# Cross-attention with two key sets on one core: heads dealt out as three blocks of five neighbours, a wait for each block, and the maxima in one transfer ahead of the third block

## The chip, the cores and the metric

The kernel runs on one core of a Trainium2 chip. The metric is the device time of one execution in microseconds (us), smaller is better. The kernel before takes 516.85 us, the median of 3 runs (515.02 to 517.22).

## What is computed

For 2 batches of 2048 tokens with 576 channels in 16 heads of 36 channels, the reference is, cut to what matters:

```python
q = _heads(lin(hidden_states, Wq), HEADS)
k, v = _heads(lin(enc, Wk), HEADS), _heads(lin(enc, Wv), HEADS)
kv, vv = _heads(lin(vip, Wk_vip), HEADS), _heads(lin(vip, Wv_vip), HEADS)
out = _sdpa(q, k, v)          # softmax(q k / sqrt(36)) v over 120 keys
vip_out = _sdpa(q, kv, vv)    # the same over 8 other keys
return lin(out, Wo) + lin(vip_out, Wo_vip) + residual
```

Inputs and results are 32-bit floats.

## The kernel before, in words

**Tiles.** The tokens are worked through in 16 units of 256 tokens: 8 steps `j`, and in each one unit of either batch `b`. Each 32-bit operand of TensorE is split into a high part and a low rest, and the products of high with high, high with low and low with high are summed, so most matmuls come in threes.

**One unit** has these stages. `queries` (L498) makes the queries in five chunks `c` of 117 or 108 channels. ScalarE copies each chunk out of PSUM as `q_hi` (L1002), VectorE makes the rest `q_lo` (L1170). A chunk holds three whole heads one below the other (parts `a` = 0, 1, 2 of 36 rows) and, in chunks 0 to 3, nine channels of head 15. `guide` (L525) makes rough scores from the high parts, VectorE reduces them to negated maxima (`maximum`, L1173), `turn_max` (L550) turns these over, ScalarE and VectorE split them into `nm_hi` (L1009) and `nm_lo` (L1190), each 32 rows of the tile `rows`. `scores` (L560) makes the scores of two heads at a time, eight times a unit, from `k_pack` and `q_pack`, 112 rows deep: 108 rows are the query high, high again, and low, and rows 108 to 111 are the maxima, so that the matmul subtracts them. ScalarE does two exponentials on each pair (L1016, L1017), GpSimd the low rest of it (L891), `values` (L573) the products with the values. The results go to `o_raw` (`keep` L1026, `add_low` L1196). Then they are rearranged into `o_all` by transfers, divided by the sums of the exponentials (spread over the rows by `spread`, L592), split, and multiplied with the output weights (`output`, L639).

**Packing.** SyncE issues every transfer (L307 to L493), in one order written out by hand. For each unit `pack_last` (L315) brings head 15 into `q_pack` by three transfers, `pack` (L328) brings part `a`, five heads, by two transfers (360 KB and 180 KB, SBUF to SBUF), and `bring_max` (L340) brings `nm_hi` into rows 108 and 109 and `nm_lo` into rows 110 and 111 by one transfer each. In `unit` (L398) the order for the next unit is: `pack_last`, the first rearrangement of the present unit (`bring_heads` 0), `pack` 0, 1, 2, `bring_max`, and then for the present unit `bring_heads` 1, `bring_vip` 0, `bring_heads` 2, `bring_sums` (L348: the sums of the exponentials into `r_sum`), `bring_vip` 1, `bring_heads` 3, `bring_tails`, the store of the unit before, and the load of x.

**Software pipeline.** While unit u does its scores and values, TensorE makes the queries and rough scores of unit u+1 and the output of unit u-1. The order on each engine is written by hand (TensorE L675, GpSimd L935, ScalarE L1069, VectorE L1274), and every engine works in order. TensorE's unit begins: queries chunk 0 of the next unit, scores 0, scores 1, queries 1 and 2, scores 2, values 0, guide 0, values 1, spread 0 and 1 of the unit before, scores 3. Scores 0 waits for all six transfers of `pack` (semaphore `packed[b]`) and both of `bring_max` (L563 to L565). ScalarE's unit begins with the copy `q_hi` of chunk 0 of the next unit, which overwrites what `pack` reads, and so waits until all six transfers have landed (L1001); behind it stand exponentials 0 and 1, `q_hi` 1, and `split_inverse` (L1035). VectorE's begins: `q_lo` 0, `invert` (L1204: the reciprocals, waits for `bring_sums`), `q_lo` 1, `low_inverse` (L1210). Spread 0 waits for `low_inverse`.

**Which head is where.** Chunk c, part a holds head 3c+a, in slot (c+1) mod 5; so part 0 of `q_pack` holds heads 3, 6, ... mixed over all pairs, and `scores` finds head h with `place_of(h)`. The first pair of scores needs parts 0 and 1, and every part is needed within the first two pairs.

Of the kernel before, what the change touches and what calls it, by code (L numbers as in the profile page):

```python
# [24 lines left out]
F32R = mybir.dt.float32r  # L25
# [5 lines left out]
HEADS = 16  # L31
P = 128
TOK = 256
BLK = TOK // P
BATCHES = 2
PARTS = 3
PACK = 4
CHUNKS = 5
# [4 lines left out]
def channel_order(head_dim):  # L43


    order, sizes = [], []
    for c in range(CHUNKS):
        rows = [head_dim * (PARTS * c + a) + d for a in range(PARTS) for d in range(head_dim)]
        if c < SHARED:
            rows += [head_dim * (HEADS - 1) + SHARED * r + c for r in range(head_dim // SHARED)]  # L50
        order += rows
        sizes.append(len(rows))
    return order, sizes


def slot(c):

    return (c + 1) % CHUNKS


def place_of(h):

    return CHUNKS * (h % PARTS) + slot(h // PARTS) if h < HEADS - 1 else h


def output_order(head_dim):
# [5 lines left out]
def build(nc, dram, out):  # L72
    D = dram["wk"].shape[0]
    S = dram["x"].shape[1]
    PAIRED = 2
    HD = D // HEADS
# [13 lines left out]
    QROWS = 3 * HD + 4  # L90
    MAXROW = 3 * HD
# [16 lines left out]
    def words(ap):  # L108

        return ap.bitcast(F32)  # L110

    with ExitStack() as ctx:
        def sem(name):
            return ctx.enter_context(nc.semaphore(name))
# [3 lines left out]
        def over(name, place, shape, dt=F32):  # L118

            return nc.alloc_sbuf_tensor_at(name, shape, dt, offset=place)  # L120

        def room(shape):

            place = top[0]
            top[0] += -(-4 * int(np.prod(shape[1:])) // 32) * 32
            return place

        def sb(name, shape, dt=F32):
            return over(name, room(shape), shape, dt)
# [15 lines left out]
        k_pack = sb("k_pack", [QROWS, BATCHES, HEADS, KEYS], F32R)  # L145
# [9 lines left out]
        q_pack = sb("q_pack", [WIDE, BATCHES, HEADS, TOK], F32R)  # L155
# [3 lines left out]
        rows = sb("rows", [P, TOK])  # L159
        r_inv, r_sum = rows[0:32], rows[32:64]  # L160
        nm_hi, nm_lo = rows[64:96].bitcast(F32R), rows[96:128].bitcast(F32R)
        r_pair = sb("r_pair", [P, TOK], F32R)

        p_hi = sb("p_hi", [P, RING, 2, TOK], F32R)
# [50 lines left out]
                             "wqhi_rdy", "wqlo_rdy", "wohi_rdy", "wolo_rdy", "wqlo_last"))  # L215

        kpacked = [sem(f"kpacked{b}") for b in range(BATCHES)]
        packed = [sem(f"packed{b}") for b in range(BATCHES)]
        last_packed = [sem(f"last_packed{b}") for b in range(BATCHES)]
        max_in = [sem(f"max_in{b}") for b in range(BATCHES)]  # L220
        otlo_rdy = [sem(f"otlo_rdy{i}") for i in range(TURNS)]
# [11 lines left out]
        def ps(name, shape):  # L233
            return ctx.enter_context(nc.psum_tensor(name, shape, F32))


        s_bank = [ps(f"s_bank{i}", [P, 2, TOK]) for i in range(2)]
# [19 lines left out]
        SMALLS = 5  # L257
        KPACKS = 2 * PARTS + 3 + 1
        LOADS = 2
        PACKS = 2 * PARTS  # L260
        LOROW = PAIRED * HD
        MAXES = 2
        JOBS = CHUNKS * BLK
        XPARTS = 3
        REPACKS = 16 * (FULL + 1 + BATCHES)
# [5 lines left out]
        def reach(eng, s, count):  # L271

            if not (isinstance(count, int) and count <= 0):
                eng.wait_ge(s, count)
# [33 lines left out]
        def _(sp):  # L308
# [19 lines left out]
            def pack(j, b, a):  # L328

                u = BATCHES * j + b  # L330
                if a == 0:
                    sp.wait_ge(qhi_rdy, CHUNKS * (u + 1))
                    sp.wait_ge(qlo_rdy, CHUNKS * (u + 1))
                high, low = (words(q[a * HD:(a + 1) * HD]).rearrange("p c n -> p (c n)") for q in (q_hi, q_lo))
                heads = slice(a * CHUNKS, (a + 1) * CHUNKS)
                sp.dma_start(words(q_pack[0:LOROW, b, heads, :]).rearrange("p h n -> p (h n)"),  # L336
                             high[:, None, :].to_broadcast([HD, PAIRED, CHUNKS * TOK])).then_inc(packed[b], 16)
                sp.dma_start(words(q_pack[LOROW:MAXROW, b, heads, :]).rearrange("p h n -> p (h n)"), low).then_inc(packed[b], 16)  # L338

            def bring_max(j, b):  # L340

                u = BATCHES * j + b
                sp.wait_ge(nmhi_rdy, u + 1)
                sp.dma_start(words(q_pack[MAXROW:MAXROW + 2, b, :, :]), words(nm_hi)).then_inc(max_in[b], 16)  # L344
                sp.wait_ge(nmlo_rdy, u + 1)
                sp.dma_start(words(q_pack[MAXROW + 2:MAXROW + 4, b, :, :]), words(nm_lo)).then_inc(max_in[b], 16)

            def bring_sums(j, b):  # L348

# [48 lines left out]
            def unit(j, b, last):  # L398
                u = BATCHES * j + b
                nj, nb = next_unit(j, b)  # L400
                more = not (last and b == 1)
                if not last:
                    sp.wait_ge(xlo_rdy, XPARTS * (u + 2))
                    load_x(j + 1, b)
                if has_last(j, b):
                    load_residual(*last_unit(j, b))
                if more:
                    pack_last(nj, nb)
                bring_heads(j, b, 0)
                if more:  # L410
                    for a in range(PARTS):
                        pack(nj, nb, a)
                    bring_max(nj, nb)
                if not more:
                    bring_early_sums()
                bring_heads(j, b, 1)
                bring_vip(j, b, 0)
                bring_heads(j, b, 2)
                bring_sums(j, b)
                bring_vip(j, b, 1)  # L420
                bring_heads(j, b, 3)
                bring_tails(j, b)
                if has_last(j, b):
                    store(*last_unit(j, b))
# [6 lines left out]
            def pack_keys(b):  # L431

                for a in range(PARTS):
                    heads = slice(a * CHUNKS, (a + 1) * CHUNKS)
                    sp.dma_start(words(k_pack[LOROW:MAXROW, b, heads]).rearrange("p h k -> p (h k)"),
                                 words(k_hi[a * HD:(a + 1) * HD, b]).rearrange("p c k -> p (c k)")).then_inc(kpacked[b], 16)
                sp.wait_ge(klo_rdy, 1)
                for a in range(PARTS):
                    heads = slice(a * CHUNKS, (a + 1) * CHUNKS)
                    sp.dma_start(words(k_pack[0:LOROW, b, heads]).rearrange("p h k -> p (h k)"),  # L440
                                 words(k_split[a * HD:(a + 1) * HD, :, b]).rearrange("p t c k -> p t (c k)")).then_inc(kpacked[b], 16)
                for row, part in ((0, k_hi), (HD, k_lo), (LOROW, k_hi)):
                    sp.dma_start(words(k_pack[row:row + HD, b, HEADS - 1]),
                                 words(part[PARTS * HD:PARTS * HD + LASTR, b, 1:CHUNKS])).then_inc(kpacked[b], 16)
                sp.wait_ge(marks_rdy, 1)
                sp.dma_start(words(k_pack[MAXROW:MAXROW + 4, b]),
                             words(marks[:])[:, None, :].to_broadcast([4, HEADS, KEYS])).then_inc(kpacked[b], 16)

            for kk in range(KC):
                rows_in, at = size(kk), kk * P  # L450
# [19 lines left out]
            sp.wait_ge(khi_rdy, 1)  # L470
            pack_keys(0)
            pack_last(0, 0)
            for part in range(PARTS):
                pack(0, 0, part)
            bring_max(0, 0)
            pack_keys(1)
            sp.wait_ge(pick_rdy, 1)
            sp.wait_ge(kdiag0_rdy, PARTS)
# [8 lines left out]
            for t in range(BLK):  # L487
                for n in range(2):
                    sp.wait_ge(y_rdy, 4 * (BATCHES * STEPS - 1) + 2 * t + n + 1)
                    cols = slice(n * HALF, (n + 1) * HALF)  # L490
                    at = slice(t * D + n * HALF, t * D + (n + 1) * HALF)
# [5 lines left out]
        def _(pe):  # L497
# [62 lines left out]
            def scores(j, b, k):  # L560

                u = BATCHES * j + b
                if k == 0:  # L563
                    pe.wait_ge(packed[b], 16 * PACKS * (j + 1))
                    pe.wait_ge(max_in[b], 16 * MAXES * (j + 1))  # L565
                reach(pe, phi_rdy, PAIRS * u + k - 1)
                for a in range(2):
                    at = place_of(2 * k + a)
                    mm = pe.matmul(s_bank[k % 2][:, a, :], k_pack[:, b, at, :], q_pack[0:QROWS, b, at, :],  # L569
                                   start=True, stop=True)  # L570
                mm.then_inc(s_ps, 1)

# [413 lines left out]
        def _(act):  # L986
# [7 lines left out]
            def queries(j, b, c):  # L994

                u = BATCHES * j + b
                act.wait_ge(q_ps, CHUNKS * u + c + 1)
                if c == 0:
                    reach(act, guide_ps, JOBS * u)

                    reach(act, packed[1 - b], 16 * PACKS * (j + b))  # L1001
                nc.scalar.copy(q_hi[0:SIZES[c], slot(c), :], q_bank[QUERY_AT[is_first(j, b)][c]][0:SIZES[c], 0:TOK]).then_inc(qhi_rdy, 1)  # L1002

            def split_max(j, b):

                u = BATCHES * j + b
                act.wait_ge(nmt_ps, u + 1)
                reach(act, max_in[1 - b], 16 * MAXES * (j + b))
                nc.scalar.copy(nm_hi, s_bank[0][0:2 * HEADS, 0, :]).then_inc(nmhi_rdy, 1)  # L1009
# [516 lines left out]
```

## Time and profile before

| | us |
|---|---|
| median of 3 runs (lowest, highest) | 516.85 (515.02, 517.22) |
| the profiled execution, whole time | 518.78 |
| its span, first to last instruction | 517.0 |
| TensorE matmuls busy | 477.2 (92%), 3460 matmuls |
| VectorE busy | 354.3 (69%) |
| ScalarE busy | 291.9 (56%) |
| GpSimd busy | 287.8 (56%) |

The profile is one execution. Busy is the time in which an engine works; PE is TensorE, PEld its weight loads, DVE VectorE, ACT ScalarE, POOL GpSimd, SPq SyncE issuing transfers. The end of a matmul is modelled, so a busy TensorE isn't TensorE at its peak, but its idle time is real. A transfer's issue ends long before its data land; a view names a transfer as releaser where its landing ended a wait. PEclk is the granted clock of TensorE as a share of 2.4 GHz. The first 85 us or so are the preparation of the keys, the values and the weights with the first unit; then come 14 even units, and the last one.

### The profile page before, as it was taken

Reading aid. Unit: us, or ns where it says so; the run is one execution under the profiler, and the core shown is the slowest. Engines: PE = TensorE matmul, PEld = TensorE weight load, DVE = VectorE, ACT = ScalarE, POOL = GpSimd, SP = SyncE. Lnnn points to the kernel's source line nnn. Section 1 sums busy time; section 2 is a strip of 40 time slices with the busy share of each in tenths; the row PEclk is TensorE's granted clock in tenths of the full one; section 3 lists DMA queues with packets and bytes.
Section 4 is the critical chain, followed back from the end, with each engine's and each line's share of the span. In section 5 each row is a group of like instructions: output and inputs, shape, how many; then the busy total and the mean of one; then the engine's idle time right before and its main releaser. Section 6 shows DMA issues by size and latency. Waiting matters only on the chain.

```text
span 517.0 us, 10967 instructions
## 1 busy us (share of the span) xinstructions
PE 477.2 (92%) x3460; PEld 448.9 (87%) x3460; DVE 354.3 (69%) x746; ACT 291.9 (56%) x586; POOL 287.8 (56%) x249
## 2 busy tenths in 40 slices
PE   6999988999999899989898999999898999996797
PEld 5485676998999899989898999989898999896687
DVE  0445357877878686869595968778686869596673
ACT  0412375847566575838483838475665748473730
POOL 2372493756657392928373757557483938371521
PEclk9979989999999999999999999999999999999699
DMA  8995265456565656565655656565655555546223
GB/s 250 356 291 143 75 193 147 130 152 184 149 190 147 162 161 163 157 156 155 164 164 136 182 146 175 154 182 143 170 164 154 160 146 175 150 118 167 75 49 137
DMA packets 34826, 83.65 MB, mean 162 GB/s; under 512 B 4874, under 2 KB 20974, under 8 KB 34038
## 3 DMA queue, kind: packets, MB, share of 16 engines
q1 hardware_dynamic: 34806, 83.40, 58.0%
q8 instruction: 11, 0.18, 0.1%
q14 instruction: 9, 0.07, 0.0%
HBM read 30.68 MB, written 9.44 MB: 78 GB/s over the span
## 4 chain that ended last, share of the span: by engine, by line
PE 55%; SPq 16%; DMA 11%; DVE 6%; issue 5%; ACT 3%; POOL 2%; DVEq 0%; ACTq 0%; POOLq 0%
PE q_bank L521 20%; PE o_bank L671 13%; PE v_bank L581 8%; SPq L336 7%; DMA q_pack<-rows 7%; PE s_bank L569 5%; PE q_bank L540 4%; SPq L338 3%; DMA raw_q<-in_wq_rest 2%; SPq L325 2%; SPq L344 2%; PE o_bank L605 2%; DVE o_raw L1196 1%; DMA q_pack<-q_lo 1%; PE v_bank L796 1%
## 5 line engine op out<-in xcount | busy, mean ns | idle before, releaser
L891 POOL TENSOR_TENSOR p_lo<-p_raw,p_hi 128x512 fp32r<-128x512 f32 x128 | 164.3, 1294 | 158.8 <-ACT p_hi L1017 155.0
L521 PE MATMUL q_bank<-x_hi,wq_hi 128*117 128x256 f32 (+1 forms) x400 | 115.4, 290 | 0.8 <-DVE wq_lo L1386 0.4
L521 PE MATMUL q_bank<-x_hi,wq_lo 128*117 128x256 f32 (+1 forms) x400 | 110.5, 285 | 0.0
L1026 ACT COPY o_raw<-v_bank 46x512 f32<-46x512 f32 x128 | 72.7, 579 | 62.8 <-PE v_bank L581 62.3
L1196 DVE TENSOR_TENSOR o_raw<-v_bank,o_raw 36x512 f32<-36x512 f32 x128 | 88.6, 693 | 16.9 <-ACT o_raw L1026 13.5
L1183 DVE TENSOR_REDUCE neg_max<-q_bank 128x3 f32<-128x360 f32 (+1 forms) x160 | 88.6, 554 | 13.5 <-PE q_bank L540 9.3
L1016 ACT ACTIVATE p_raw<-s_bank 128x512 f32<-128x512 f32 x128 | 76.6, 598 | 34.0 <-PE s_bank L569 27.0
L521 PE MATMUL q_bank<-x_lo,wq_hi 128*117 128x256 f32 (+1 forms) x320 | 91.3, 285 | 0.0
L671 PE MATMUL o_bank<-wo_hi,ot_hi 128*128 128x288 f32 x300 | 90.7, 302 | 0.6 <-DVE ot_hi L1263 0.6
L671 PE MATMUL o_bank<-wo_lo,ot_hi 128*128 128x288 f32 x300 | 87.0, 296 | 0.0
L1017 ACT ACTIVATE p_hi<-s_bank 128x512 fp32r<-128x512 f32 x128 | 76.0, 594 | 0.0
L521 PEld LDWEIGHTS q_bank<-x_hi,wq_hi 128*117 128x117 f32 (+1 forms) x400 | 72.8, 182 | 3.6 <-DVE wq_lo L1386 1.2
L581 PE MATMUL v_bank<-p_hi,v_st 128*100 128x256 f32 x256 | 69.3, 292 | 6.8 <-POOL p_lo L891 4.3
L521 PEld LDWEIGHTS q_bank<-x_hi,wq_lo 128*117 128x117 f32 (+1 forms) x400 | 72.7, 182 | 0.0
L671 PE MATMUL o_bank<-wo_hi,ot_lo 128*128 128x288 f32 x240 | 71.1, 296 | 0.0
L569 PE MATMUL s_bank<-q_pack,k_pack 112*128 112x256 f32 x256 | 51.1, 292 | 19.4 <-issue 10.8
L1002 ACT CAST q_hi<-q_bank 117x256 fp32r<-117x256 f32 (+1 forms) x80 | 30.3, 379 | 68.1 <-PE q_bank L521 68.0
L581 PE MATMUL v_bank<-p_lo,v_st 128*100 128x256 f32 x256 | 67.6, 286 | 0.0
L1170 DVE TENSOR_TENSOR q_lo<-q_bank,q_hi 117x256 fp32r<-117x256 f32 (+1 forms) x80 | 34.0, 425 | 43.7 <-ACT q_hi L1002 42.7
L569 PEld LDWEIGHTS s_bank<-q_pack,k_pack 112*128 112x128 f32 x256 | 41.2, 195 | 22.5 <-issue 22.5
L880 POOL TENSOR_TENSOR x_lo<-x_raw,x_hi 128x512 fp32r<-128x512 f32 x32 | 41.1, 1287 | 32.6 <-ACT x_hi L992 23.1
L521 PEld LDWEIGHTS q_bank<-x_lo,wq_hi 128*117 128x117 f32 (+1 forms) x320 | 58.4, 182 | 0.0
(154 smaller groups left out, 903.8 us busy)
## 6 DMA issues: line engine op xcount, KB each, us to landing
q_pack<-q_hi SPq DMA_DIRECT2D x48, 360.0 KB
x_raw<-in_xt SPq DMA_DIRECT2D x16, 640.0 KB, 6.8
resid<-in_x SPq DMA_DIRECT2D x16, 576.0 KB, 4.6
q_pack<-q_lo SPq DMA_DIRECT2D x48, 180.0 KB
out<-resid SPq DMA_DIRECT2D x15, 576.0 KB, 5.5
o_all<-o_raw SPq DMA_DIRECT2D x64, 128.0 KB, 2.6
o_all<-o_raw SPq DMA_DIRECT2D x48, 64.0 KB
raw_a<-in_wk SPq DMA_DIRECT2D x4, 288.0 KB, 4.6
```

The lines of the kernel that those rows point to most:

```text
L336: sp.dma_start(words(q_pack[0:LOROW, b, heads, :]).rearrange("p h n -> p (h n)"), high[:, None, :].to_broadcast([HD, PAIRED, CHUNKS * TOK] ...
L521: mm = pe.matmul(bank[0:m, 0:TOK], w[0:k, kk, at:at + m], x[0:k, kk, :], start=(n == 0), stop=(n == len(terms) - 1))
L569: mm = pe.matmul(s_bank[k % 2][:, a, :], k_pack[:, b, at, :], q_pack[0:QROWS, b, at, :], start=True, stop=True)
L581: mm = pe.matmul(v_bank[k % 2][0:VC, a, :], v_st[:, b, h, :], p[:, k % RING, a, :], start=(p is p_hi), stop=(p is p_lo))
L671: mm = pe.matmul(out_bank[t, False][n][:, 0:HALF], o, w, start=(i == 0), stop=(i == len(terms) - 1))
L880: nc.gpsimd.tensor_tensor(x_lo[:, c], x_raw[:, c], x_hi[:, c], ALU.subtract).then_inc(xlo_rdy, 1)
L891: nc.gpsimd.tensor_tensor(p_lo[:, k % RING], p_raw[:, k % RING], p_hi[:, k % RING], ALU.subtract).then_inc(plo_rdy, 1)
L1016: nc.scalar.activation(p_raw[:, k % RING], s_bank[k % 2][:], ACT.Exp, scale=SCALE)
L1017: nc.scalar.activation(p_hi[:, k % RING], s_bank[k % 2][:], ACT.Exp, scale=SCALE).then_inc(phi_rdy, 1)
L1026: nc.scalar.copy(o_raw[:, 2 * k:2 * k + 2, :], v_bank[k % 2][0:KEPT]).then_inc(kept, 1)
L1183: nc.vector.reduce_max(neg_max[:, t, 0, to], bank[:, :, 0:ENC], AX.X, negate=True)
L1196: nc.vector.tensor_tensor(o_raw[0:HD, 2 * k:2 * k + 2, :], v_bank[k % 2][LO_AT:VC], o_raw[0:HD, 2 * k:2 * k + 2, :], ALU.add).then_inc(add ...
```

## The change

The channels are ordered anew: chunk c, part a now holds head 5a + slot(c), so that part 0 of `q_pack` is heads 0 to 4, part 1 heads 5 to 9, part 2 heads 10 to 14, and head h stands at place h (`place_of` goes). The weights are laid out in the new order ahead of the launch, so the matmuls, copies and reductions keep their number and shapes. The one semaphore for the packing of a batch becomes one for each part. Scores 0 waits for the maxima and part 0, scores 2 (heads 4 and 5) for part 1, scores 5 (heads 10 and 11) for part 2. The two transfers of maxima, 32 KB each, become one of 64 KB that waits for both `nm_hi` and `nm_lo`. In SyncE's order this transfer, and its waits, stand between part 1 and part 2. ScalarE's copy of chunk 0 still waits for all three parts, now by three waits.

```diff
-        rows = [head_dim * (PARTS * c + a) + d for a in range(PARTS) for d in range(head_dim)]
+        rows = [head_dim * (CHUNKS * a + slot(c)) + d for a in range(PARTS) for d in range(head_dim)]
...
-def place_of(h):
...
+        nm_both = rows[64:128].bitcast(F32R)
...
-        packed = [sem(f"packed{b}") for b in range(BATCHES)]
+        packed = [[sem(f"packed{a}{b}") for b in range(BATCHES)] for a in range(PARTS)]
...
-        PACKS = 2 * PARTS
+        PACKS = 2
...
-        MAXES = 2
+        MAXES = 1
...
                 sp.wait_ge(nmhi_rdy, u + 1)
-                sp.dma_start(words(q_pack[MAXROW:MAXROW + 2, b, :, :]), words(nm_hi)).then_inc(max_in[b], 16)
                 sp.wait_ge(nmlo_rdy, u + 1)
-                sp.dma_start(words(q_pack[MAXROW + 2:MAXROW + 4, b, :, :]), words(nm_lo)).then_inc(max_in[b], 16)
+                sp.dma_start(words(q_pack[MAXROW:MAXROW + 4, b, :, :]), words(nm_both)).then_inc(max_in[b], 16)
...
-                    for a in range(PARTS):
-                        pack(nj, nb, a)
+                    pack(nj, nb, 0)
+                    pack(nj, nb, 1)
                     bring_max(nj, nb)
-                if not more:
+                    pack(nj, nb, 2)
+                else:
                     bring_early_sums()
...
-            for part in range(PARTS):
-                pack(0, 0, part)
+            pack(0, 0, 0)
+            pack(0, 0, 1)
             bring_max(0, 0)
+            pack(0, 0, 2)
             pack_keys(1)
...
                 if k == 0:
-                    pe.wait_ge(packed[b], 16 * PACKS * (j + 1))
                     pe.wait_ge(max_in[b], 16 * MAXES * (j + 1))
+                for a in range(PARTS):
+                    if a * CHUNKS // 2 == k:
+                        pe.wait_ge(packed[a][b], 16 * PACKS * (j + 1))
                 reach(pe, phi_rdy, PAIRS * u + k - 1)
                 for a in range(2):
-                    at = place_of(2 * k + a)
-                    mm = pe.matmul(s_bank[k % 2][:, a, :], k_pack[:, b, at, :], q_pack[0:QROWS, b, at, :],
+                    h = 2 * k + a
+                    mm = pe.matmul(s_bank[k % 2][:, a, :], k_pack[:, b, h, :], q_pack[0:QROWS, b, h, :],
                                    start=True, stop=True)
...
-                    reach(act, packed[1 - b], 16 * PACKS * (j + b))
+                    for a in range(PARTS):
+                        reach(act, packed[a][1 - b], 16 * PACKS * (j + b))
```

## Rows read from the trace of the kernel before

**Rows 1.** The page, busy time by engine
```profile
PE 477.2 (92%) x3460; PEld 448.9 (87%) x3460; DVE 354.3 (69%) x746; ACT 291.9 (56%) x586; POOL 287.8 (56%) x249
```
**Rows 2.** Waits: who waited for whom, us in total, times, longest
```profile
PE s_bank L569 <- issue: 10.8, 9, 2.1
...
PE s_bank L569 <- DMA q_pack<-rows: 8.6, 7, 1.5
```
**Rows 3.** Timeline of TensorE, first scores of units: start, duration [idle before <-releaser]
```profile
90.10 0.71 PE L569 MATMUL s_bank<-q_pack,k_pack 112*128 112x256 f32 x4 [1.59 <-issue]
...
282.69 0.73 PE L569 MATMUL s_bank<-q_pack,k_pack 112*128 112x256 f32 x4 [1.35 <-DMA q_pack<-rows]
...
447.79 0.71 PE L569 MATMUL s_bank<-q_pack,k_pack 112*128 112x256 f32 x4 [1.28 <-issue]
...
475.35 0.73 PE L569 MATMUL s_bank<-q_pack,k_pack 112*128 112x256 f32 x4 [2.07 <-issue]
```
**Rows 4.** Timeline of SyncE's transfer issues in one unit
```profile
267.43 0.84 SPq L336 DMA_DIRECT2D q_pack<-q_hi  x1
268.31 0.76 SPq L338 DMA_DIRECT2D q_pack<-q_lo  x1
269.12 2.87 SPq L336 DMA_DIRECT2D q_pack<-q_hi  x1
272.04 1.11 SPq L338 DMA_DIRECT2D q_pack<-q_lo  x1
273.19 1.11 SPq L336 DMA_DIRECT2D q_pack<-q_hi  x1
274.35 0.92 SPq L338 DMA_DIRECT2D q_pack<-q_lo  x1
275.31 1.63 SPq L344 DMA_DIRECT2D q_pack<-rows  x1
277.00 1.12 SPq L346 DMA_DIRECT2D q_pack<-rows  x1
278.25 0.62 SPq L362 DMA_DIRECT2D o_all<-o_raw  x1
...
280.58 0.66 SPq L353 DMA_DIRECT2D rows<-o_raw  x1
```
**Rows 5.** Timeline of VectorE, the same unit
```profile
274.96 0.42 DVE L1190 TENSOR_TENSOR rows<-s_bank,rows 32x256 fp32r<-32x256 f32 x1 [0.62 <-ACT rows L1009]
...
284.19 1.74 DVE L1204 RECIPROCAL rows<-rows 32x256 f32<-32x256 f32 x1 [1.82 <-DMA rows<-o_raw]
...
286.48 0.82 DVE L1210 TENSOR_TENSOR r_pair<-rows,r_pair 32x256 fp32r<-32x256 f32 x1
```
**Rows 6.** Timeline of TensorE, spread 0 and 1 of two units
```profile
260.28 0.64 PE L605 MATMUL o_bank<-r_pair,pick 128*128 128x256 f32 x4
...
287.94 0.64 PE L605 MATMUL o_bank<-r_pair,pick 128*128 128x256 f32 x4
```
**Rows 7.** Windows: busy us, then PEclk, DMA share, GB/s
```profile
268.00:271.50 3.50, 3.50 (x28) 3.49 (x27) 3.38 (x10) 2.82 (x6) 2.79 (x3) 1.00 0.70 174
271.50:272.50 1.00, 1.00 (x10) 1.00 (x9) 0.78 (x5) 0.00 (x0) 1.00 (x2) 1.00 0.17 41
```
**Rows 8.** Timeline of ScalarE, the same unit
```profile
281.53 0.37 ACT L1002 CAST q_hi<-q_bank 117x256 fp32r<-117x256 f32 x1 [3.51 <-PE q_bank L521]
283.31 0.60 ACT L1016 ACTIVATE p_raw<-s_bank 128x512 f32<-128x512 f32 x1 [1.40 <-PE s_bank L569]
```
**Rows 9.** Timeline of SyncE, maxima of the first and the last unit
```profile
54.48 0.69 SPq L344 DMA_DIRECT2D q_pack<-rows  x1
...
468.55 0.96 SPq L344 DMA_DIRECT2D q_pack<-rows  x1
```
**Rows 10.** Timelines of SyncE and VectorE: the quickest transfer of sums
```profile
418.92 0.66 SPq L353 DMA_DIRECT2D rows<-o_raw  x1
...
421.92 1.74 DVE L1204 RECIPROCAL rows<-rows 32x256 f32<-32x256 f32 x1 [1.52 <-DMA rows<-o_raw]
```

More of the change, by code:

```diff
@@ L58, in slot @@
     return (c + 1) % CHUNKS
-def place_of(h):
-    return CHUNKS * (h % PARTS) + slot(h // PARTS) if h < HEADS - 1 else h
 def output_order(head_dim):
@@ L336, in pack @@
                 sp.dma_start(words(q_pack[0:LOROW, b, heads, :]).rearrange("p h n -> p (h n)"),
-                             high[:, None, :].to_broadcast([HD, PAIRED, CHUNKS * TOK])).then_inc(packed[b], 16)
-                sp.dma_start(words(q_pack[LOROW:MAXROW, b, heads, :]).rearrange("p h n -> p (h n)"), low).then_inc(packed[b], 16)
+                             high[:, None, :].to_broadcast([HD, PAIRED, CHUNKS * TOK])).then_inc(packed[a][b], 16)
+                sp.dma_start(words(q_pack[LOROW:MAXROW, b, heads, :]).rearrange("p h n -> p (h n)"), low).then_inc(packed[a][b], 16)
             def bring_max(j, b):
```

## The prediction

> **What bounds the kernel now.** I read the busy times first: TensorE is busy 92% of the span [rows 1], so a change that touches only transfers can win at most TensorE's idle time. The waits say where that is: 10.8 + 8.6 = 19.4 us of it stand before the scores matmuls, in 16 places [rows 2], one a unit; 2.07 us of this are in the last unit [rows 3]. The other 17.3 us lie almost wholly in the 14 even units, 1.2 us each. From the scores at 90.10 to those at 447.79 are 13 periods, 27.5 us each [rows 3]; without the wait a period would be 26.3 us.
>
> What the wait is for is seen in one unit. SyncE issues the six packing transfers from 267.43 to 275.27, then the maxima until 278.12 [rows 4]; the scores start at 282.69, released by the maxima after 1.35 us of idling [rows 3], so TensorE was there at 281.34. The maxima's low part was ready at 275.38 (274.96 + 0.42) [rows 5]. So the maxima are not late in the making; they are last in a line of transfers, and what they wait behind is the packing.
>
> Next comes what is nearly late. The sums of the exponentials are issued at 280.58 [rows 4], VectorE inverts them at 284.19 after idling 1.82 us for them, and `low_inverse` ends at 287.30 (286.48 + 0.82) [rows 5]. Spread 0 needs that, and starts at 287.94 [rows 6]. That slack of 0.64 us is the number that decides here: TensorE can be moved ahead by 0.64 us in a unit before spread 0 waits for the sums, unless these move too.
>
> **The change part by part.**
>
> *Heads in new places.* Matmuls, copies and reductions keep number and shape; no cost. The added waits (TensorE 2, ScalarE 2 a unit) are on semaphores that are mostly long reached; I cost them at nothing, hidden by the work already queued on both engines.
>
> *The maxima ahead of part 2, in one transfer.* It can be issued when the low part is ready, at 275.4. Its issue takes between 0.69 and 0.96 us [rows 9] (the first is one with nothing before it, the second one that came 0.6 us after part 2 in the last unit). From issue to use, the present second transfer took 5.69 us (277.00 to 282.69) [rows 3, 4]; the quickest small transfer, of sums, took 3.00 us (418.92 to 421.92) [rows 10]. So the maxima are there between 278.4 and 281.1, before TensorE at 281.34. The wait of 1.2 us is gone at either end: 14 x 1.2 = 16.8 us that TensorE could win.
>
> On the pages: by the Trainium skill, DMA: Bandwidth & Descriptors, section on why a DMA increments its semaphore by 16, a transfer runs on as many of the 16 engines as divide the outermost sizes of both sides, so 2 for each transfer now and 4 for the new one, which halves the rows an engine has to move. No row here shows single engines; the landing could by this only come earlier, and the sum stays.
>
> *Part 2 behind the maxima.* SyncE now stands idle from 273.15 to 275.4 and then issues maxima and part 2. Part 2 costs 1.11 + 0.92 us as now, or 0.84 + 0.76 as part 0 [rows 4]. SyncE is through at 275.4 + 0.96 + 2.03 + 0.1 for the gaps = 278.5, or at 275.4 + 0.69 + 1.60 + 0.1 = 277.8; now it is at 278.25. One transfer fewer thus pays for the idling: between 0.45 us earlier and 0.25 later, I take 0.
>
> But what follows part 2 on the queue is `bring_heads` 1, `bring_vip` 0, `bring_heads` 2 and the sums, and now they come right behind 540 KB. That is the unknown cost. A transfer issued right behind a part is held: part 1's first takes 2.87 us where part 0's takes 0.84, so +2.0; the small transfer of maxima behind part 2 takes 1.63 where it takes 0.69 alone, so +0.9 [rows 4, 9]. Bounds for `bring_heads` 1 are 0 and +2.0; I take +0.9, since it is a small transfer right behind a part's second, as that one is. A later issue isn't a landing later by as much: the sums now take 3.61 us from issue to use (280.58 to 284.19) [rows 4, 5] and can do it in 3.00 [rows 10], so 0.6 are absorbed. The sums land 0.3 us later. Spread 0 can then be moved ahead by 0.64 - 0.3 = 0.34 us instead of 1.2: 14 x 0.34 = 4.8 us. The rest of the wait stands again, before spread 0 or before guide 0, whose `q_lo` 1 is queued behind `invert` on VectorE.
>
> *ScalarE behind part 2.* The copy `q_hi` 0 starts at 281.53 [rows 8] and needs part 2 landed; the exponentials are queued behind it, on them GpSimd and values 0 and 1. Part 0's data keep the DMA engines at 0.70 from 268.0 to 271.5, and they stand at 0.17 after that [rows 7], so a part takes 3.5 us, from 0.6 us after its first issue. Part 2's, issued at 276.2, are through at 280.3 and seen as landed between 281.5 and 282.9 (the latter: its last issue at 277.2 and the 5.7 us of the maxima). The present exponentials start at 283.31; with TensorE 0.34 us ahead they would be due at 282.97. The copy ends at 281.9 to 283.3. I take nothing, and up to 0.3 us a unit for the range.
>
> *The first unit.* Part 2 moves from long before the maxima (54.48) [rows 9] to behind them, and so lands some 6 to 7 us later, at about 61, where ScalarE's first copy and exponential 0 wait for it. GpSimd's other work covers about as much there; I take 0.5 us lost, bounds 0 and 2.
>
> *The last unit.* No copy of queries stands in ScalarE's way and the inverse is made behind exponential 2, so the 2.07 us of waiting [rows 3] go nearly whole: 1.9 us.
>
> The sum: 4.8 + 1.9 - 0.5 = 6.2 us. The profiled execution took 518.78 us and becomes 512.6; the median is 1.9 us below the profiled one, so 510.7, which I round to 510.5.
>
> **The rivals.**
>
> *The whole wait is won.* If the queue is clear by then (the maxima's landing is off the path, SyncE is at `bring_heads` 1 by 277.8 and isn't held), the sums are issued 0.45 us earlier and TensorE moves ahead by 1.1 us: 14 x 1.1 + 1.9 - 0.5 = 16.8 us, 500 us. For it: from 271.5 to 272.5 the DMA engines stand nearly idle [rows 7] although transfers are queued, so there is room. Against: every transfer that now comes right behind a part's pair is held [rows 4].
>
> *Slower: the sums behind part 2.* If `bring_heads` 1 is held as part 1's first is, by 2.0 us, and SyncE comes 0.25 later to it, the sums land 1.65 us later (0.6 absorbed). That exceeds the slack by 1.0 us: 14 x 1.0 - 1.4 = 12.6 us more, 529.5 us. It decides from a delay of the sums of 0.74 us on, where nothing is won. The Trainium skill, same page, section on queues, rings and completion order, speaks for this rival: each DMA engine takes a queue's descriptors in ring order. By that rule the sums stand behind part 2's data, through at 280.3, and behind two or three small transfers; what now lies before them there is the maxima. Between this and the forecast lies no change, with the sums 0.6 to 0.9 us later.
>
> *It doesn't do what it says.* If SyncE reached the maxima's place only after 277.0, they would land no earlier than now. Against: part 1 ends at 273.15 [rows 4]. Under 5%, and within no change.
>
> **How the numbers follow.** 0.5%, 2.6 us, is about what a measurement of this kernel can tell from no change. Forecast (3 to 11 us won): 0.42. Whole wait won: 0.18. No change: 0.15. Slower: 0.25, since the sign hangs on a slack of 0.64 us and a hold of 0 to 2 us. So faster 0.60, same 0.15, slower 0.25. The range of the forecast alone is 505 to 514. The asked range reaches down to the whole wait, 499, and up into the slower case to 523, leaving out its worst part.
>
> **What would show it.** Right: the scores matmuls of the even units start with no wait for maxima; the idle time shows before spread 0 (L605) or guide 0, released by `low_inverse` or `q_lo`, about 0.9 us a unit; `bring_heads` 1 takes some 1.5 us to issue; VectorE still idles for the sums; the period is 27.2 us. Wrong: `bring_heads` 1 takes 0.6 us and the period falls to 26.4; or it takes over 2 us and the period exceeds 27.5; or ScalarE idles before `q_hi` 0 for the packing beyond 283 and exponential 0 is later than now.

## The result, and the profile after

The changed kernel takes 540.34 us, the median of 4 runs (535.97 to 542.17), against 517.04 us for the kernel before in the same job: ratio 1.0432, 95% interval 1.0348 to 1.0517. It is slower by 23 us; I had forecast 510.5 us, with a quarter of the chance on slower. Its profiled span is 540.4 us against 517.0.

The page of the changed kernel, busy time by engine, and then a group of ScalarE (line, operation, count | busy, mean ns | idle before and what ended most of it):

```profile
PE 486.4 (90%) x3460; PEld 450.5 (83%) x3460; DVE 348.6 (65%) x746; ACT 288.0 (53%) x586; POOL 286.3 (53%) x249
...
L1002 ACT CAST q_hi<-q_bank 117x256 fp32r<-117x256 f32 (+1 forms) x80 | 30.2, 379 | 93.0 <-DMA q_pack<-q_lo 78.8
```

The counts of instructions are those of before [rows 1]; no work was added. The waits of the changed kernel (us in total, times, longest):

```profile
ACT q_hi L1002 <- DMA q_pack<-q_lo: 78.8, 15, 8.4
...
DVE rows L1204 <- DMA rows<-o_raw: 26.1, 15, 5.1
...
PE q_bank L537 <- DVE q_lo L1170: 15.2, 16, 1.2
...
PE q_bank L518 <- DVE q_lo L1170: 11.2, 15, 2.1
...
ACT o_raw L1026 <- DMA o_all<-o_raw: 8.3, 13, 1.9
```

The scores matmuls, which led the waits of TensorE before [rows 2], are gone from it. In their place TensorE waits for `q_lo`: before guide 0 (L537) and before queries 2 (L518). Behind that stands ScalarE waiting for part 2 of the packing. SyncE's issues in one even unit of the changed kernel:

```profile
261.61 0.63 SPq L341 DMA_DIRECT2D q_pack<-rows  x1
262.28 0.83 SPq L332 DMA_DIRECT2D q_pack<-q_hi  x1
263.16 0.74 SPq L334 DMA_DIRECT2D q_pack<-q_lo  x1
264.02 2.47 SPq L357 DMA_DIRECT2D o_all<-o_raw  x1
266.59 1.11 SPq L377 DMA_DIRECT2D o_all<-o_raw  x1
267.88 0.57 SPq L357 DMA_DIRECT2D o_all<-o_raw  x1
268.62 0.70 SPq L348 DMA_DIRECT2D rows<-o_raw  x1
```

And in the same unit VectorE (the low maxima; the inverse; its low part):

```profile
261.11 0.42 DVE L1190 TENSOR_TENSOR rows<-s_bank,rows 32x256 fp32r<-32x256 f32 x1 [0.62 <-ACT rows L1009]
...
271.65 1.74 DVE L1204 RECIPROCAL rows<-rows 32x256 f32<-32x256 f32 x1 [1.60 <-DMA rows<-o_raw]
...
273.93 0.41 DVE L1210 TENSOR_TENSOR r_pair<-rows,r_pair 32x256 fp32r<-32x256 f32 x1
```

ScalarE's copy of chunk 0 in the same unit (timeline):

```profile
269.22 0.37 ACT L1002 CAST q_hi<-q_bank 117x256 fp32r<-117x256 f32 x1 [5.03 <-DMA q_pack<-q_lo]
```

And TensorE's scores 0, and its two waits (timeline):

```profile
267.33 0.64 PE L568 MATMUL s_bank<-q_pack,k_pack 112*128 112x256 f32 x4
...
270.11 0.38 PE L518 MATMUL q_bank<-x_hi,wq_hi 128*117 128x256 f32 x1 [0.47 <-DVE q_lo L1170]
...
273.90 0.44 PE L537 MATMUL q_bank<-k_diag,q_hi 117*128 117x384 f32 x1 [1.11 <-DVE q_lo L1170]
```

All is best read from the end of the low maxima, 261.53 (261.11 + 0.42) here and 275.38 before [rows 5]. Scores 0 starts 5.80 us after it with no wait, where it started 7.31 us after it: the wait that the change was to remove is removed. `bring_heads` 1 is reached after 2.49 us (2.87 before), then takes 2.47 us to issue instead of 0.62, and `bring_vip` 1.11 instead of 0.68. The inverse starts after 10.12 us; before it was 8.81 [rows 4, 5]. TensorE stands 1.11 us at guide 0, and is at spread 0 at 274.64, after 13.11 us (12.56 before [rows 6]).

Where the 23.4 us of span lie follows from the starts of the low maxima (L1190). Those of the changed kernel, first unit, second, third, last but one, and last:

```profile
56.82 0.42 DVE L1190 TENSOR_TENSOR rows<-s_bank,rows 32x256 fp32r<-32x256 f32 x1 [0.27 <-ACT rows L1009]
...
89.90 0.42 DVE L1190 TENSOR_TENSOR rows<-s_bank,rows 32x256 fp32r<-32x256 f32 x1 [1.63 <-ACT rows L1009]
...
118.29 0.42 DVE L1190 TENSOR_TENSOR rows<-s_bank,rows 32x256 fp32r<-32x256 f32 x1 [0.63 <-ACT rows L1009]
...
461.67 0.42 DVE L1190 TENSOR_TENSOR rows<-s_bank,rows 32x256 fp32r<-32x256 f32 x1 [0.62 <-ACT rows L1009]
491.19 0.42 DVE L1190 TENSOR_TENSOR rows<-s_bank,rows 32x256 fp32r<-32x256 f32 x1 [0.62 <-ACT rows L1009]
```

In the kernel before they start at 54.48, 82.18, 110.03, 440.14 and 468.56. So the preparation took 2.3 us more; the first unit 33.1 instead of 27.7 us, 5.4 more; the 12 periods from the third to the last but one 28.6 instead of 27.5 us each, 13.3 more; the two periods at their ends 1.6 more; and what follows 0.8 more. The 2.3 us of preparation are scatter: in the kernels below this start lies anywhere between 52.5 and 56.8.

### The profile page after: what moved, and what is told of

It is laid out like the page before. It is cut to its first block, busy times and chain, and to the rows that moved or that the text cites. A ratio compares the mean times of both kernels' runs of the same rounds, so it can differ in the third digit from the quotient of the medians.

```text
span 540.4 us, 10990 instructions
## 1 busy us (share of the span) xinstructions
PE 486.4 (90%) x3460; PEld 450.5 (83%) x3460; DVE 348.6 (65%) x746; ACT 288.0 (53%) x586; POOL 286.3 (53%) x249
## 4 chain that ended last, share of the span: by engine, by line
PE 55%; DMA 14%; SPq 14%; DVE 8%; issue 6%; ACT 3%; POOL 0%; DVEq 0%; ACTq 0%
PE o_bank L670 18%; PE v_bank L580 10%; PE q_bank L518 9%; SPq L357 6%; DMA rows<-o_raw 6%; PE q_bank L537 5%; DMA o_all<-o_raw 5%; SPq L377 4%; DVE o_raw L1196 3%; PE s_bank L568 3%; ACT o_raw L1026 2%; DMA x_raw<-in_xt 2%; PE o_bank L604 2%; PE q_bank L787 1%; PE v_bank L795 1%
## 5 line engine op out<-in xcount | busy, mean ns | idle before, releaser
L518 PE MATMUL q_bank<-x_hi,wq_hi 128*117 128x256 f32 (+1 forms) x400 | 117.1, 293 | 13.7 <-DVE q_lo L1170 11.2
L518 PE MATMUL q_bank<-x_hi,wq_lo 128*117 128x256 f32 (+1 forms) x400 | 110.3, 284 | 0.0
L518 PE MATMUL q_bank<-x_lo,wq_hi 128*117 128x256 f32 (+1 forms) x320 | 90.9, 284 | 0.0
L518 PEld LDWEIGHTS q_bank<-x_hi,wq_hi 128*117 128x117 f32 (+1 forms) x400 | 72.4, 181 | 19.3 <-DVE q_lo L1170 14.3
L580 PE MATMUL v_bank<-p_hi,v_st 128*100 128x256 f32 x256 | 71.0, 299 | 7.7 <-DVE o_raw L1196 4.2
L537 PE MATMUL q_bank<-k_diag,q_hi 117*128 117x384 f32 (+1 forms) x160 | 57.6, 364 | 17.4 <-DVE q_lo L1170 15.2
L518 PEld LDWEIGHTS q_bank<-x_hi,wq_lo 128*117 128x117 f32 (+1 forms) x400 | 72.3, 181 | 0.0
L518 PEld LDWEIGHTS q_bank<-x_lo,wq_hi 128*117 128x117 f32 (+1 forms) x320 | 58.1, 182 | 0.0
L670 PEld LDWEIGHTS o_bank<-wo_hi,ot_hi 128*128 128x128 f32 x300 | 56.8, 189 | 1.0 <-issue 0.8
```

The costliest lines, as they stand in the source:

```text
L518: mm = pe.matmul(bank[0:m, 0:TOK], w[0:k, kk, at:at + m], x[0:k, kk, :], start=(n == 0), stop=(n == len(terms) - 1))
L537: mm = pe.matmul(bank[:, 0:PARTS * KEYS], q_hi[0:SIZES[c], slot(c), t * P:(t + 1) * P], k_diag[0:SIZES[c], b, slot(c), :, :], start=True, ...
L580: mm = pe.matmul(v_bank[k % 2][0:VC, a, :], v_st[:, b, h, :], p[:, k % RING, a, :], start=(p is p_hi), stop=(p is p_lo))
L670: mm = pe.matmul(out_bank[t, False][n][:, 0:HALF], o, w, start=(i == 0), stop=(i == len(terms) - 1))
```

## The experiments

Times are medians, and ratios are to the kernel before as it ran beside each.

**The order undone.** Part 2 ahead of the maxima again; the rest of the change stays.

```diff
                     pack(nj, nb, 1)
-                    bring_max(nj, nb)
                     pack(nj, nb, 2)
+                    bring_max(nj, nb)
```

> The changed kernel with part 2 put back ahead of the maxima in SyncE's order, in the loop and in the first unit; heads in their new places, waits by part and the single transfer of maxima stay. Theory (the order costs the time: what follows part 2 on SyncE's queue is held, and ScalarE's copy waits for part 2): all of the loss goes, and since SyncE has one issue of about 1.1 us fewer and the maxima are seen before TensorE asks for them, the wait of 1.2 us a unit goes too: 500 to 508 us, below before. Rival 1 (the new places or the finer waits cost it): stays at 535 to 542. Rival 2 (one transfer brings nothing, it lands when the second of the two did): 515 to 519 as before.

Measured: 504.48 us (503.04 to 506.17), ratio to before 0.9753 (0.9712 to 0.9794). It is the best version found that computes the same result, and beats both kernels. Against the changed kernel only the order differs, in the loop and in the first unit, and that is worth 36 us. SyncE's issues in one unit of it:

```profile
269.59 1.40 SPq L341 DMA_DIRECT2D q_pack<-rows  x1
271.12 1.01 SPq L357 DMA_DIRECT2D o_all<-o_raw  x1
272.23 0.77 SPq L377 DMA_DIRECT2D o_all<-o_raw  x1
273.17 0.57 SPq L357 DMA_DIRECT2D o_all<-o_raw  x1
273.92 0.71 SPq L348 DMA_DIRECT2D rows<-o_raw  x1
```

The low maxima and the inverse on VectorE:

```profile
269.09 0.42 DVE L1190 TENSOR_TENSOR rows<-s_bank,rows 32x256 fp32r<-32x256 f32 x1 [0.62 <-ACT rows L1009]
277.19 1.74 DVE L1204 RECIPROCAL rows<-rows 32x256 f32<-32x256 f32 x1 [0.63 <-DMA rows<-o_raw]
```

The sums are issued 4.4 us after the low maxima (5.2 before, 7.1 changed) and the inverse starts after 7.7 us (8.8 before, 10.1 changed). The scores at 275.55 start without a wait; in the whole run 1.8 us of TensorE's waits, in 5 places, are for the maxima before scores, where 19.4 us stood before scores in the kernel before. The one transfer begins 0.08 us after the low maxima are ready (269.59 less 269.51); before, the second of the two began 1.62 us after them (277.00 less 275.38), as the first had been held for 1.63 us. The 12 periods from 110.53 to 427.73 (starts of L1190) are 26.4 us each, close to the 26.3 us that TensorE is busy in a period of the kernel before.

**Only the places of the heads and the waits by part.** As above, with two transfers of maxima again:

```diff
-                sp.wait_ge(nmlo_rdy, u + 1)
-                sp.dma_start(words(q_pack[MAXROW:MAXROW + 4, b, :, :]), words(nm_both))...
+                sp.dma_start(words(q_pack[MAXROW:MAXROW + 2, b, :, :]), words(nm_hi))...
+                sp.wait_ge(nmlo_rdy, u + 1)
+                sp.dma_start(words(q_pack[MAXROW + 2:MAXROW + 4, b, :, :]), words(nm_lo))...
```

> As the run before, and the maxima in two transfers again, so that only the new places of the heads and the waits by part are left of the change. Theory: within 0.5% of before (515 to 520 us), since the maxima stay last and scores 0 waits for them. Rival 1 (the new places or the waits cost it): 530 us or more.

Measured: 517.72 us, ratio 0.9989 (0.9955 to 1.0022). Places and finer waits cost nothing and bring nothing by themselves.

**Only the single transfer**, in the kernel before: heads in their old places, one semaphore, maxima at the end.

> The kernel before with one edit, the two transfers of maxima made one, in their old place at the end; heads in their old places and one semaphore. It tells how much of the gain of max_last_one (504.5 us) is the single transfer. Theory (scores 0 waits for the maxima alone, as the last to land, so places and finer waits bring nothing): the same 502 to 507 us. Rival (parts 1 and 2 need not have landed for scores 0, and that helps): 509 to 516 us.

Measured: 505.02 us, ratio 0.9723 (0.9655 to 0.9791). The gain is that of the first experiment, so it is that of the one transfer in place of two.

**ScalarE's wait taken away by other data.** Part 2 is packed from a constant tile, so the copy needn't wait for it.

```diff
+                if a == 2:
+                    high, low = (words(w[a * HD:(a + 1) * HD])...[:, 0:CHUNKS * TOK] for w in (wq_hi, wq_lo))
...
-                    for a in range(PARTS):
+                    for a in range(2):
                         reach(act, packed[a][1 - b], 16 * PACKS * (j + b))
```

> The changed kernel, where the two transfers of part 2 read a constant tile of weights (same shapes and sizes), so heads 10 to 14 are scored with other data and ScalarE's copy need not wait for part 2; its wait for it is left out. It tells the two waits apart. Theory (both bind: the copy waits for part 2, and the inverse for the sums): TensorE's waits for q_lo 0 before queries 2 (0.75 us a unit) go, but the sums still come 1.4 us later than before, so guide 0 and spread 0 still wait: 525 to 535 us. Rival A (ScalarE's wait is all of it): 515 us or less. Rival B (the sums are all of it): 538 to 541 us, but for the first unit, where some 4 us come back in every case.

Measured: 550.31 us (549.59 to 553.45), above every forecast. In its waits the copy's for part 2 is gone, and the inverse's for the sums has grown to 49.8 us in 15 places:

```profile
DVE rows L1206 <- DMA rows<-o_raw: 49.8, 15, 5.0
```

TensorE comes to guide 0 earlier and waits there in one piece, where the changed kernel split the wait in 0.47 and 1.11 us. One such place on TensorE's timeline:

```profile
276.06 0.44 PE L539 MATMUL q_bank<-k_diag,q_hi 117*128 117x384 f32 x1 [1.74 <-DVE q_lo L1172]
```

A window just after it, and one behind a wait of 2.08 us in the next unit (the figure behind the five busy times is PEclk):

```profile
277.30:280.30 3.00, 3.00 (x17) 3.00 (x16) 2.53 (x7) 2.02 (x4) 1.97 (x2) 0.52 0.63 233
...
307.00:311.00 4.00, 4.00 (x33) 3.77 (x31) 3.82 (x11) 3.61 (x9) 3.08 (x3) 1.00 0.68 219
```

The granted clock is 0.52 of 2.4 GHz in the first, nearly all at the level of 1.2 GHz: 17 matmuls fall in 3 us, where a window of 1 us at the full clock holds 10 [rows 7]. In 8 of 13 even units the clock fell so behind this wait, in 5 it didn't. The run's mean clock is 0.949, the changed kernel's 0.974, so its time can't price ScalarE's wait. Its periods can: the five in which the clock stayed at 1.00 are 28.6 to 28.8 us long (starts of the low maxima), as the changed kernel's 28.6, and the others 29.4 to 30.0. So ScalarE's wait costs nothing in an even unit, and the 10 us that this run lies above the changed kernel are about what the clock took. The sums alone hold TensorE as long: the inverse starts 9.98 us after the low maxima (273.81 less 263.83), and spread 0 comes 12.98 us after them against 13.11 in the changed kernel.

**The sums first behind part 2.**

```diff
+                if more:
+                    bring_sums(j, b)
                 bring_heads(j, b, 1)
                 bring_vip(j, b, 0)
                 bring_heads(j, b, 2)
-                bring_sums(j, b)
+                if not more:
+                    bring_sums(j, b)
```

> The changed kernel with bring_sums issued right behind part 2, ahead of bring_heads 1, bring_vip 0 and bring_heads 2. Theory (both bind): the sums are issued at about 2.6 us after the low maxima are ready instead of 7.1, are held there for up to 2.4 us, and land 1 to 2 us earlier; the inverse no longer holds guide 0 and spread 0, but the copy behind part 2 stays: 528 to 536 us. Rival A (ScalarE's wait is all of it): no change, 538 to 542 us. Rival B (the sums are all of it): 515 to 522 us.

Measured: 547.82 us, slower than the changed kernel, so all three theories as written fail. SyncE's row of the sums:

```profile
264.29 2.22 SPq L348 DMA_DIRECT2D rows<-o_raw  x1
```

And two of the waits:

```profile
ACT o_raw L1029 <- DMA o_all<-o_raw: 28.3, 13, 4.0
...
DVE o_all L1229 <- DMA o_all<-o_raw: 19.4, 13, 1.9
```

The hold stays at the first place behind part 2 and now falls on the sums' own transfer; what is pushed back is the rearrangement, for which `keep` 0 and the normalisation wait. So it isn't the sums alone that are needed soon but SyncE's whole list behind part 2. I changed the theory to that.

**The list set free.** Constant data as above, and part 2 issued behind `bring_tails`, at the end of the unit; in the first unit it stands ahead of the maxima.

> As const_part2 (part 2 reads constant weights, heads 10 to 14 are scored with other data, ScalarE's copy doesn't wait for it), but part 2 is issued at the end of SyncE's unit, behind bring_tails, and in the first unit ahead of the maxima. The maxima still stand behind part 1 with the same wait, and every transfer is still made. Theory (the 540 KB right ahead of the rearrangement and the sums hold SyncE's list, and that list is the cost): bring_heads 1 takes 0.6 us to issue, the sums land before TensorE asks, a unit takes 26.4 us as TensorE's work: 500 to 507 us. Rival (SyncE's idling for the low maxima, or the transfers' total, is the cost): 530 us or more.

Measured: 497.73 us (495.69 to 499.0), ratio 0.9578 (0.9508 to 0.9648). In the loop the maxima stand where the change put them, with the same wait, and every transfer is made. `bring_heads` 1 right behind the maxima:

```profile
266.73 0.64 SPq L343 DMA_DIRECT2D q_pack<-rows  x1
267.50 0.63 SPq L359 DMA_DIRECT2D o_all<-o_raw  x1
```

It takes 0.63 us instead of 2.47, and no wait of the inverse for the sums is left. From 550.3 to 497.7 us only part 2's place differs. By the profiles the first unit makes 7.2 us of that (34.54 less 27.37) and the lower clock some 9 (8 units of 1.1). The 12 periods from the third low maxima on are 26.1 us each, against 28.6 to 28.8 at the full clock (29.3 over all 12). So the maxima's place and SyncE's idling for them cost nothing; the loss in the loop comes of part 2 ahead of the list.

**A control for the constant data**, in the order of the first experiment.

> A control for the two runs with constant data: part 2 reads constant weights as there, but stands ahead of the maxima as in max_last_one. If the constant source itself costs or brings nothing, it takes what max_last_one takes, 502 to 507 us; if reading the weights' tile slows TensorE or the transfers, over 510 us; if ScalarE's wait for part 2 cost something in max_last_one, 498 to 501 us.

Measured: 505.64 us (500.29 to 506.07), ratio 0.9788 (0.9728 to 0.9848), as the first experiment's 504.48 and 0.9753. The constant source costs nothing, and ScalarE's wait costs nothing in that order.

**Could the real part 2 go late?** The changed kernel with part 2 behind `bring_sums`.

> The changed kernel with the real part 2, issued behind bring_sums in the loop (in the first unit ahead of the maxima). The list of the sums is then not held, and only ScalarE's copy, which overwrites what part 2 reads, can be late. Theory (ScalarE's wait is a second lock, hidden in the changed kernel behind the later sums): part 2 lands some 10 to 12 us after the low maxima are ready, 4 to 5 us after the copy is due, so TensorE waits 3 us or more a unit before queries 2: 545 to 575 us. Rival (ScalarE's wait costs nothing in any order): 500 to 508 us.

Measured: 578.98 us, ratio 1.1188 (1.1097 to 1.1278), a little above the forecast. Its waits:

```profile
ACT q_hi L1003 <- DMA q_pack<-q_lo: 112.6, 14, 8.4
...
PE q_bank L519 <- DVE q_lo L1171: 51.4, 14, 3.9
```

TensorE waits 3.7 us a unit (51.4 / 14) before queries 2, with the sums' issue free. The mean granted clock of this run was 0.92, 0.98 in the best version, so part of the loss is again clock after idling. The hold has moved to `bring_vip` 1, the first behind part 2 now:

```profile
278.65 2.35 SPq L377 DMA_DIRECT2D o_all<-o_raw  x1
```

ScalarE's copy is a second lock: part 2 can neither stand ahead of the list nor behind it while the copy overwrites what it reads. Whether part 2 issued by another engine would free both was not tried.

**The first unit alone put back.**

> The changed kernel, with part 2 put back ahead of the maxima only in the first unit, ahead of the loop; the loop is unchanged. Theory: of the 23 us lost, the first unit's part comes back, since ScalarE's first copy there waited 8.4 us for part 2: 5 us less than the changed kernel, 533 to 537 us. Rival (that wait is covered by GpSimd's setup work, as I predicted): 0.5 to 1 us less, 539 to 541 us.

Measured: 534.74 us (532.66 to 535.58), ratio 1.0288 (1.0214 to 1.0362), 5.6 us less than the changed kernel. In its profile the first unit is 27.2 us long, where it was 33.1. So ScalarE's wait there in the changed kernel was not covered:

```profile
65.16 0.37 ACT L1002 CAST q_hi<-q_bank 117x256 fp32r<-117x256 f32 x1 [8.37 <-DMA q_pack<-q_lo]
```

**What holds an issue.** The best version with each doubled transfer of 360 KB made two of 180 KB. The key rows are not reordered with it, so the doubled query rows meet other key rows; work and shapes are the same but for the count.

> max_last_one with each doubled transfer of 360 KB made two of 180 KB from the same rows (three transfers of 180 KB a part instead of 360 and 180). A look at what holds an issue. Theory 1 (an issue is held while the data ahead of it are too many): the sum of the issue times of a unit's packing stays within 1.5 us of 7.7 us, the hold sits on the transfer that begins part 1 or the one behind it. Theory 2 (the hold is by number of transfers): it moves one transfer earlier in bytes and the packing takes 10 us or more to issue. Time 502 to 512 us by theory 1, above 512 by theory 2.

Measured: 515.11 us, ratio 0.992 (0.985 to 0.9989). The nine issues take 8.9 us (267.03 to 275.97), the six took 7.9 us (261.53 to 269.40), and the time lies above theory 1's range while the issues lie within it. In that unit the longest issue is 1.91 us, where one transfer of 360 KB took 2.9. The run decides for neither theory. What releases a held issue stays open.

## Why the prediction was wrong, by its own steps

**The bound, and the wait removed: right.** The maxima were last in a line, they are there before TensorE with the change, and the 17 us of waiting before the scores are gone.

**A slack before the inverse's users as what decides: right, but at another place.** The wait shows before guide 0, one of the two places named, and not before spread 0. The slack at guide 0 was 0.92 us (`q_lo` 1 ends at 286.38, guide 0 starts at 287.30), and `low_inverse` took 0.41 us in the changed kernel instead of 0.82, so it ended 0.30 us ahead of spread 0 (274.34 to 274.64).

**SyncE reaches `bring_heads` 1 between 0.45 us earlier and 0.25 later: right,** 0.38 us earlier (2.49 against 2.87).

**The hold of `bring_heads` 1: the step that failed.** I took +0.9 us between bounds of 0 and +2.0, by the row of the small transfer of maxima. It was +1.85, nearly what part 1's first transfer showed, and `bring_vip` got +0.43 more, which I had not priced. The likeness that mattered seems to be place, not size: part 1's first and `bring_heads` 1 both come 1.7 us after the first transfer of a part that had only small transfers right ahead of it, while the maxima before stood behind three parts in a row. In that place 32, 64 and 128 KB were held nearly alike (2.22, 2.35 and 2.47 us). The sums were late by 1.3 us (10.12 less 8.81) where I took 0.3. The Trainium skill, DMA: Bandwidth & Descriptors, section Queues, rings and completion order, says that each DMA engine takes the descriptors of a ring in order; by that rule the sums would lie behind part 2's data. The trace doesn't show them held there: part 2 was seen as landed at 269.22, 0.6 us after the sums' issue began, and they take 3.03 us from issue to use (268.62 to 271.65), against 3.61 before. So the delay is all in the issue.

**ScalarE behind part 2 at nothing: right in the sum of the even units, but only because the sums were later still.** Part 2 was seen as landed 7.7 us after the low maxima (269.22), where my range ended at 7.5, and TensorE waits 0.4 to 0.9 us before queries 2. Without this wait it lost the same at guide 0 (constant data, the periods at the full clock). Where part 2 went later still, this lock cost more than the other.

**The rearrangement: left out.** I asked only when the sums land. `keep` 0 waits for the rearrangement too, 8.3 us in 13 places, and the way from spread 0 to the next low maxima grew from 15.10 us (260.28 to 275.38) to 15.47 (274.64 to 290.11, L1190 starting at 289.69). That this wait makes the 0.37 us is likely, but no run shows it alone.

**The first unit: wrong by a factor of ten,** 5.4 us lost instead of 0.5; GpSimd's other work didn't cover it. **The last unit: wrong in sign,** 0.8 us lost after its low maxima, instead of 1.9 won: there the inverse waits 5.05 us for the sums. Together 7.6 us of the difference to the forecast (4.9 and 2.7).

**The slower rival** had the right mechanism, at 529.5 us, with a chance of 0.25, and my range of 499 to 523 left that figure out. It had the sums 1.65 us late (1.3 measured) and 14 us lost in the even units, where the profiles show 13.3 + 1.6 = 14.9. That its 14 is so near is partly luck: by its own sum the 1.31 us would have cost 0.67 us a unit, 9.4 us in 14 units. In the unit shown spread 0 came 0.55 us later (13.11 less 12.56), and another 0.37 us came behind it, which the rival lacked too. What else it lacked of the profiles' 23.4 is the first unit (4.9 more) and the last (2.7 more); 2.3 are the scatter of the preparation.

What I didn't ask was what one transfer instead of two is worth by itself: 13 us, twice the 6.2 us forecast for the whole change, and without the cost of the new place.

## What to carry to other kernels

Before a large transfer is moved behind an urgent small one, list what follows it on the issuing queue: all of that is held as well, and each entry's first user must be checked, not only the nearest. Price the hold by the row that stands in the same place behind the same load; here the row of like size had it wrong. And when a change bundles "fewer transfers" with "another order", try the first alone: here it is a gain of 2.5%, and the order turned it into a loss of 4%.

## What the runs showed of the hardware

The issue of a transfer of 128 KB (`bring_heads` 1) on SyncE took 0.6 us behind three parts and two transfers of maxima (the kernel before) or with part 2 out of the way, 1.0 to 1.8 us behind three parts and one transfer of maxima, and 2.4 to 2.5 us right behind a part's two transfers (540 KB), 1.7 us after the first of them began. In that last place one of 32 KB took 2.1 to 2.3 us, one of 64 KB 1.9 to 2.6 us and one of 360 KB 2.8 to 3.0 us, in the even units: its own size made little of the hold. The DMA engines were busy 0.58 of the time over these units.

TensorE's clock is granted in full (1.00) over the even units of the kernel before, with one idling of 0.5 to 1.6 us in each, and over those of the changed kernel, with two of 0.4 to 0.9 and 0.8 to 1.2 us. With one idling of 1.7 to 2.3 us before guide 0 (constant data) it fell to 1.2 GHz for some 3 us in 8 units of 13, and the length of the idling doesn't tell them apart: it stayed full behind one of 2.14 us and fell behind one of 1.68. A wait gathered in one piece thus came with a loss that the same wait in two pieces didn't have, 550.3 us against 540.3; a period in which the clock fell was 29.4 to 30.0 us long, one in which it stayed 28.6 to 28.8.
